# Attention of a vision transformer on one core: weighted values in two groups a turn, row maxima of five slots in halves

**Profile.** The page is one execution under the profiler, slowest core; times in us unless marked ns, Lnnn a source line. Parts: engine busy times, 40 slices in busy tenths (PEclk is TensorE's granted clock), DMA queues, the critical chain, the costliest instruction groups (busy, mean ns, idle before and its releaser), DMA issues. The chain is left out here.

```text
span 3685.9 us, 88052 instructions
## 1 busy us (share of the span) xinstructions
PE 3368.9 (91%) x29690; PEld 2588.6 (70%) x29690; DVE 2363.2 (64%) x6342; ACT 2062.0 (56%) x4044; POOL 2260.1 (61%) x2635
## 2 busy tenths in 40 slices
PE   7999999989999999999998999989798998878983
PEld 4577887767777677787776778768444886656762
DVE  2267777657777566777666777757796777765110
ACT  0156666646666665666665666667685653223331
POOL 0356664676666286666457666638695873464886
PEclk9999999999999999999999999999898999989997
DMA  6866675047667215667603666730111223132443
GB/s 220 268 111 126 129 130 99 8 88 132 128 126 131 48 36 109 125 129 129 118 9 72 125 127 129 130 62 2 47 37 28 76 76 49 52 86 55 68 62 33
DMA packets 456139, 342.51 MB, mean 93 GB/s; under 512 B 70659, under 2 KB 440171, under 8 KB 455659
## 3 DMA queue, kind: packets, MB, share of 16 engines
q1 hardware_dynamic: 404483, 275.92, 38.6%
q10 hardware_dynamic: 24224, 46.44, 3.7%
q0 software_dynamic: 27136, 16.42, 3.2%
HBM read 227.92 MB, written 109.29 MB: 91 GB/s over the span
## 5 line engine op out<-in xcount | busy, mean ns | idle before, releaser
L795 DVE TENSOR_REDUCE a_neg_max<-a_S 99x4 f32<-99x788 f32 x1024 | 1003.4, 980 | 487.3 <-PE a_S L346 483.6
L558 ACT ACTIVATE a_shared<-a_St 99x792 f32<-99x792 f32 (+1 forms) x1024 | 851.2, 831 | 639.1 <-PE a_St L363 627.9
L346 PE MATMUL a_S<-a_k_st,a_q_st 96*99 96x197 bf16 x4096 | 540.1, 254 | 39.4 <-DVE a_neg_max L795 39.4
L363 PE MATMUL a_St<-a_q_st,a_k_st 99*99 99x198 bf16 (+1 forms) x4096 | 529.7, 252 | 50.3 <-DMA a_q_st<-a_max_rows 33.4
L346 PEld LDWEIGHTS a_S<-a_k_st,a_q_st 96*99 96x99 bf16 x4096 | 391.3, 126 | 255.2 <-DVE a_neg_max L795 217.5
L382 PE MATMUL a_O<-a_shared,a_v_aug 99*32 99x198 f32 (+1 forms) x8192 | 465.8, 340 | 0.4
L363 PEld LDWEIGHTS a_St<-a_q_st,a_k_st 99*99 99x99 bf16 (+1 forms) x4096 | 391.5, 126 | 80.5 <-DMA a_q_st<-a_max_rows 38.8
L382 PEld LDWEIGHTS a_O<-a_shared,a_v_aug 99*32 99x32 f32 (+1 forms) x8192 | 247.2, 110 | 84.7 <-issue 1.9
L707 POOL CAST a_parts<-a_q_k 128x792 bf16<-128x792 f32 x128 | 108.1, 844 | 319.7 <-issue 281.9
L687 POOL CAST a_max_parts<-a_neg_max 99x32 bf16<-99x32 f32 x128 | 27.1, 212 | 408.1 <-DVE a_neg_max L795 408.1
L498 PEld LDWEIGHTS a_O<-a_w,a_shared 128*99 128x99 f32 x2048 | 243.5, 167 | 40.8 <-issue 23.2
(11 more groups left out here) (271 smaller groups left out, 7314.1 us busy)
## 6 DMA issues: line engine op xcount, KB each, us to landing
a_shared<-in_x ACTq DMA_DIRECT2D x64, 594.0 KB, 4.9
spill_q<-a_parts SPq DMA_DIRECT2D x384, 99.0 KB
spill_k<-a_parts SPq DMA_DIRECT2D x384, 99.0 KB
a_k_st<-spill_k SPq DMA_DIRECT2D x128, 297.0 KB
a_q_st<-spill_q SPq DMA_DIRECT2D x128, 297.0 KB
a_k_st<-spill_k SPq DMA_DIRECT2D x128, 198.0 KB
a_q_st<-spill_q SPq DMA_DIRECT2D x128, 198.0 KB
a_k_st<-spill_k SPq DMA_DIRECT2D x128, 99.0 KB
```

Source lines behind the costliest of these rows:

```text
L346: mm = nc.tensor.matmul(S[0:TC, j // 2, j % 2 * TB:j % 2 * TB + NTOK], q_st[p % 4][0:SPLIT, head, b * TB + c * TC:b * TB + (c + 1) * TC], ...
L363: mm = nc.tensor.matmul(St[0:keys, j // 2, j % 2 * TB:(j % 2 + 1) * TB], k_st[p][:, head, first:first + keys], q_st[p][:, head, b * TB:(b ...
L558: nc.scalar.activation(probs[0:keys, u % 4, :].rearrange("p (x t) -> p x t", x=2), St[0:keys, :, 0:2 * TB], ACT.Exp).then_inc(s["probs"], 1)
L795: nc.vector.tensor_reduce(out.rearrange("p (x y) -> p x y", x=2), S[0:TC, :, 0:2 * TB].rearrange("p x (y t) -> p x y t", y=2)[:, :, :, 0:N ...
```

**Old kernel.**

- time, median of 3 (range): 3684.76 us (3676.3 to 3685.69)
- the profiled execution: its time, its span: 3687.79 us, 3685.9 us
- busy over the span: PE 91%, PEld 70%, DVE 64%, ACT 56%, POOL 61%
- busy from 900 to 1000 us, inside one layer's attention: PE 98.84, PEld 79.79, DVE 75.23, ACT 67.95, POOL 66.01 us of 100
- granted TensorE clock there: 1.00 of full speed

**Task.**

```python
for i in range(DEPTH):
    y = layernorm(h, ln1_w[i], ln1_b[i])
    qkv = (y @ qkv_w[i] + qkv_b[i]).reshape(B, NTOK, 3, HEADS, hd)
    qkv = qkv.transpose(2, 0, 3, 1, 4)
    q, k, v = (qkv[0], qkv[1], qkv[2])
    attn = jax.nn.softmax(jnp.einsum('bhnd,bhmd->bhnm', q, k) * scale, axis=-1)
    o = jnp.einsum('bhnm,bhmd->bhnd', attn, v)
    o = o.transpose(0, 2, 1, 3).reshape(B, NTOK, DIM)
    h = h + (o @ proj_w[i] + proj_b[i])
    ...
```

**Modification.** The two `pv` groups of an image are issued one behind the other, after slots 0 and 4, where four single groups stood after slots 0, 2, 4 and 6. For this the weights have five places where there were four, and each exponential has its own place and its own `pv` to wait for. The row maxima of five of a pair's eight score groups (0, 2, 3, 4, 7) are taken in two instructions, one for each bank of S, and the semaphores count halves. The turned maxima and their copy come one slot earlier on TensorE and ahead of two row maxima and the norm on VectorE. The second pair of statistics (`bn(2)`) stands behind `o_norm`. v is split in two around slot 6, o's transposes move by a piece, and k is made in the bank M2 where it was made in M0.

```diff
+MAX_IN_HALVES = (0, 2, 3, 4, 7)
+PROBS_AT = (3, 0, 1, 4, 2, 0, 1, 4)
+PROBS_FREE = (-3, -1, 0, 0, -1, 1, 2, 2)
...
 def scores(l, i, p, even, u):
-                    wait(pe, s["row_max"], 8 * at(l, i) + u)
                     for j in range(4):
+                        if j % 2 == 0:
+                            wait(pe, s["row_max"], 16 * at(l, i) + 2 * u - 1 + j // 2)
...
-                    mm.then_inc(s["scores"], 1)
+                        if j % 2 == 1:
+                            mm.then_inc(s["scores"], 1)
...
 TensorE, attn
                     slot(0)
                     if last:
+                        pv(l, i - 1, p - 1, 1, 0)
                         pv(l, i - 1, p - 1, 1, 1)
...
                     slot(2)
-                    if now:
-                        pv(l, i, p, 0, 0)
...
-                    slot(3)
                     if last:
                         o_turn(l, i - 1, 1)
+                    slot(3)
...
-                    slot(4)
...
                         nc.tensor.matmul(M2[0:96, 0:TC], max_parts[:].rearrange("p k n -> p (k n)"), ident[:],
                                          start=True, stop=True).then_inc(s["max_turned"], 1)
+                    slot(4)
                     if now:
+                        pv(l, i, p, 0, 0)
                         pv(l, i, p, 0, 1)
                     slot(5)
...
+                        v(0)
                     slot(6)
-                    if now:
-                        pv(l, i, p, 1, 0)
-                    slot(7)
+                    if live(3):
+                        v(2).then_inc(s["v"], 1)
                     if now:
                         o_turn(l, i, 0)
+                    yield
+                    slot(7)
...
+                            wait(pe, s["max_copied"], at(l, i + 2))
+                            to = M2
+                        nc.tensor.matmul(to[:, 0:PW], m.wk, yT[(p + 1) % 4][:], start=True, stop=True).then_inc(s["k"], 1)
...
 VectorE, row_max
+                    if u in MAX_IN_HALVES:
+                        for x in range(2):
+                            wait(dve, s["scores"], 16 * at(l, i) + 2 * u + x + 1)
+                            nc.vector.tensor_reduce(out[:, x, :], of[:, x], AX.X, ALU.max,
+                                                    negate=True).then_inc(s["row_max"], 1)
...
 VectorE, attn
                     if then:
                         row_max(l, i + 2, p + 2, 0)
-                    if live(6):
-                        bn(2)
-                    if then:
-                        row_max(l, i + 2, p + 2, 1)
                     yield
-                    if last:
-                        o_norm(l, i - 1, 1)
                     if nxt:
                         wait(dve, s["max_turned"], at(l, i + 2))
                         wait(dve, max_rd[(p + 1) % 2], 48 * (even + (p + 1) // 2))
                         nc.vector.tensor_copy(max_rows[(p + 1) % 2][:], M2[0:96, 0:TC]).then_inc(s["max_copied"], 1)
                     if then:
+                        row_max(l, i + 2, p + 2, 1)
+                    if last:
+                        o_norm(l, i - 1, 1)
+                    if live(6):
+                        bn(2)
+                    if then:
                         row_max(l, i + 2, p + 2, 2)
```

More of the change, by code:

```diff
@@ L187, in layers_phase @@
         probs, gl0, gl1, m_xn0, m_xn1, m_yT0, m_yT1, oT0, oT1, o_sb, o_n = places(
-            [(TC, 16 * TB), (128, 2 * PW), (128, 2 * PW), (TC, 4 * D), (TC, 4 * D), (128, PW), (128, PW),
+            [(TC, 20 * TB), (128, 2 * PW), (128, 2 * PW), (TC, 4 * D), (TC, 4 * D), (128, PW), (128, PW),
              (128, PW), (128, PW), (128, PW), (TC, 2 * D)])
-        probs, o_n = probs.rearrange("p (u t) -> p u t", u=4), o_n.rearrange("p (c d) -> p c d", d=D)
+        probs, o_n = probs.rearrange("p (u t) -> p u t", u=5), o_n.rearrange("p (c d) -> p c d", d=D)
         gl = [x.rearrange("p (h t) -> p h t", h=2) for x in (gl0, gl1)]
@@ L383, in pv @@
                                                   v_aug[p % 4][0:keys, 2 * b + c, half * 4 + j, :],
-                                                  probs[0:keys, 2 * half + c, j * TB:(j + 1) * TB],
+                                                  probs[0:keys, PROBS_AT[4 * b + 2 * half + c], j * TB:(j + 1) * TB],
                                                   start=(c == 0), stop=(c == 1))
@@ L433, in attn @@
                         wait(pe, s["oT"], 2 * at(l, i - 1))
-                        wait(pe, s["k_f"], at(l, i + 5))
-                        peeled(i, ("v_aug", at(l, i + 3)), ("q_f", at(l, i + 4)))
+                        wait(pe, s["v_aug"], at(l, i + 3))
                         for t in range(4):
@@ L445, in attn @@
                         wait(pe, s["xn"], at(l, i + 6))
-                        wait(pe, s["max_copied"], at(l, i + 1))
-                        peeled(i, ("yT", at(l, i + 5)), ("m_yT", y(TURNED_PART)))
+                        wait(pe, s["k_f"], at(l, i + 5))
+                        peeled(i, ("yT", at(l, i + 5)), ("max_copied", at(l, i + 1)), ("m_yT", y(TURNED_PART)))
                         for t in range(4):
@@ L462, in attn @@
                         wait(pe, s["yT"], at(l, i + 6))
-                        peeled(i, ("max_copied", at(l, i + 1)), ("m_yT", y(MAXED_PART)))
+                        peeled(i, ("k_f", at(l, i + 5)), ("max_copied", at(l, i + 1)), ("m_yT", y(MAXED_PART)))
                         nc.tensor.matmul(M2[0:96, 0:TC], max_parts[:].rearrange("p k n -> p (k n)"), ident[:],
                                          start=True, stop=True).then_inc(s["max_turned"], 1)
+                    slot(4)
                     if now:
+                        pv(l, i, p, 0, 0)
                         pv(l, i, p, 0, 1)
@@ L470, in attn, with v @@
                         oT_turn(l, i - 1, 1)
+                    def v(t0):
+                        for t in (t0, t0 + 1):
+                            mm = nc.tensor.matmul(M0[0:TC, t * D:(t + 1) * D], yT[(p + 3) % 4][:, t * TC:(t + 1) * TC], m.wv,
+                                                  start=True, stop=True)
+                        return mm
                     if live(3):
@@ L473, in attn @@
                         peeled(i, ("h_done", at(l, i - 1)), ("k_f", at(l, i + 5)))
[L474 to L478, removed]
+                        v(0)
                     slot(6)
-                    if now:
-                        pv(l, i, p, 1, 0)
-                    slot(7)
+                    if live(3):
+                        v(2).then_inc(s["v"], 1)
                     if now:
                         o_turn(l, i, 0)
+                    yield
+                    slot(7)
                     if live(5):
                         wait(pe, s["yT"], at(l, i + 6))
-                        wait(pe, s["v_aug"], at(l, i + 4))
-                        peeled(i, ("q_f", at(l, i + 5)), ("k_f", at(l, i + 5)), ("h_done", at(l, i - 1)))
                         if isinstance(i, int) and i < 0:
+                            wait(pe, s["v_aug"], at(l, i + 4))
+                            wait(pe, s["q_f"], at(l, i + 5))
+                            wait(pe, s["k_f"], at(l, i + 5))
                             wait(pe, s["w_done"], l + 1)
-                        nc.tensor.matmul(M0[:, 0:PW], m.wk, yT[(p + 1) % 4][:], start=True, stop=True).then_inc(s["k"], 1)
+                            to = M0
+                        else:
+                            wait(pe, s["max_copied"], at(l, i + 2))
+                            to = M2
+                        nc.tensor.matmul(to[:, 0:PW], m.wk, yT[(p + 1) % 4][:], start=True, stop=True).then_inc(s["k"], 1)
                 def mlp(l, k, turned, maxed):
@@ L556, in exp @@
                     wait(act, s["scores_t"], 8 * at(l, i) + u + 1)
-                    wait(act, s["pv"], 4 * at(l, i) + u // 2 - 1)
-                    nc.scalar.activation(probs[0:keys, u % 4, :].rearrange("p (x t) -> p x t", x=2),
+                    wait(act, s["pv"], 4 * at(l, i) + PROBS_FREE[u])
+                    nc.scalar.activation(probs[0:keys, PROBS_AT[u], :].rearrange("p (x t) -> p x t", x=2),
                                          St[0:keys, :, 0:2 * TB], ACT.Exp).then_inc(s["probs"], 1)
@@ L581, in attn @@
                         wait(act, s["lo"], at(l, i + 4))
-                        nc.scalar.activation(q_k[:, 1, :], M0[:, 0:PW], ACT.Identity, bias=m.bk).then_inc(s["k_f"], 1)
+                        made = M0 if isinstance(i, int) and i <= 0 else M2
+                        nc.scalar.activation(q_k[:, 1, :], made[:, 0:PW], ACT.Identity, bias=m.bk).then_inc(s["k_f"], 1)
+                    if last:
+                        o_copy(l, i - 1, 1)
                     if now:
@@ L585, in attn @@
                     if last:
-                        o_copy(l, i - 1, 1)
+                        oT_copy(l, i - 1, p - 1, 0)
                     if now:
@@ L589, in attn @@
```

(29 more changed lines are left out.)

**Forecast.** TensorE was taken to set the attention turn of 14.54 us. Savings of 0.4 and 0.2 less 0.3 gave net 0.3 to 0.35 us, times 128 some 42 us: 3642 us, 8 times in 10 between 3585 and 3690.

**Outcome.** Run time went up by 0.57%.

| | before | after |
|---|---|---|
| time, median of 16 | 3684.79 us (3674.46 to 3700.9) | 3702.67 us (3694.6 to 3719.27) |
| ratio | | 1.0057, 95% interval 1.0042 to 1.0072 |
| span of the profiled execution | 3685.9 us | 3711.6 us |

The kernel became slower by 0.6%. Some 42 us less had been forecast. The profiled execution of after is one of its longer ones (25.7 us over that of before, where the medians lie 17.9 apart), so a single stretch of it is not read to the last microsecond.

What follows compares the result with a forecast made beforehand.

Steps and rivals of the forecast that it cites:

- Joining the weighted values saves about 0.4 us a turn: TensorE's attention turn: two groups side by side share one entry and one drain, 0.1 to 0.3 us for each of two joins.
- The wait for the maxima goes, 0.2 us a turn: Slot 0 waits for the maxima's DMA, 4.3 us in some 20.6 turns; copying the maxima a slot earlier removes it.
- The exponential's cycle gives 0.3 us back: With St single, about 1.5 us a slot: slots 5 and 7 stall 0.2 us each, others under 0.1; 0.3 a turn lost.
- The gain of a full turn times 128: Net gain of 0.3 to 0.35 us in each of 128 attention turns, some 42 us in all.
- The halves bring little by themselves and keep the light slots from stalling: Row maxima on VectorE: little gain alone, lighter slots kept from stalling; perhaps 0.15 us more each, 0.8 a turn, within idle time.
- The strongest way to the other side: Exponential's cycle 1.6 us in all five light slots, joins save nothing: 0.9 us stalls against 0.2 saved, near 3775 us.

**Why the prediction was wrong.**

Some 42 us less had been forecast, and the kernel took 17.9 us more (3702.67 against 3684.79). The main cause is that the wait for the row maxima stayed. The transfer that brings them to the operands of the transposed scores is issued behind 1.2 MB of loads on the same queue, and copying the maxima a slot earlier did not shorten the wait: full turns were 0.40 us longer than the shortest one on the average, and are 0.45 us longer now. With those loads issued behind the maxima, and nothing else changed, the kernel took 3654.23 us, some 43 less than the changed kernel (3697 us on that chip) and 22 less than the kernel before (3675.99).

With the wait still there, the gain was nearly gone, and what the change lost elsewhere decided the sign. In the profiles, the 25 turns in the middle of each layer, 100 full turns in all, went from 14.42 to 14.33 us each, 8.5 us less. The stretches in which a layer's first turns are interleaved with the last steps of the fully connected part ahead of it grew by 17.2 us, and the layers' ends, where the last three turns run out, by 12.5 us.

- **Joining the weighted values saves about 0.4 us a turn: held.** From transposed scores past a joined pair to the next scores it is 1.99 us, with a single group it was 1.27, and without a group it is 0.34. Two slots with one group each took 2.54 us and a joined pair with an empty slot takes 2.33, which is 0.42 us a turn for two joins.
- **The wait for the maxima goes, 0.2 us a turn: this step failed, in size and in direction.** The size came from 4.3 us of idle time on the row of the matmuls from 850 to 1150 us, some 20 turns, and that understates the wait: on the row of the weight loads (PEld) the same transfer was waited for 5.2 us. The turn with 0.31 us of wait ahead of the matmul was 0.52 us longer than the shortest (14.54 against 14.02), and over all full turns the excess was 0.40 us (14.42 against 14.02). And copying the maxima a slot earlier did not remove it: full turns are now 0.45 us longer than the shortest (14.33 against 13.88). The queue of the kernel before, in one turn:

```profile
902.28 1.44 SPq L305 DMA_DIRECT2D a_q_st<-spill_q  x3
906.39 1.84 SPq L290 DMA_DIRECT2D a_q_st<-a_max_rows  x3
```

  The maxima were issued 2.67 us after the last of the six stack loads had been (906.39 against 902.28 + 1.44). In the changed kernel they are issued 0.29 us after it (913.41 against 913.12), and there the loads ahead of them keep the DMA engines busy until 919 (a share of 1.06 from 911 to 919). Counted from each full turn's first GpSimd instruction for the maxima (median), they are issued after 2.0 us where it was 4.5, with the stack loads at 0.2 and 0.3: what the copy gained was spent behind the loads. With the loads issued behind the maxima the landing time fell from 5.2 us (median, 850 to 1150 us) to 2.1, the average full turn to 13.97 us and the kernel to 3654.23 us. No run gave the maxima a queue of their own, so whether another queue beside the loads would do as well is open. The Trainium skill (DMA: Bandwidth & Descriptors, section on queues, rings and completion order) says that each DMA engine takes the descriptors of one queue in ring order; the issue order and the landing times here agree.
- **The exponential's cycle gives 0.3 us back: held as a sum, not slot by slot.** The shortest turn lost 0.14 us where the joins saved 0.42, so 0.28 came back. As a wait for an exponential 0.21 of it is seen in a shortest turn of the changed kernel, in slot 6; slots 5 and 7, for which 0.2 of stall each had been forecast, take 1.33 and 1.37 us (901.37 to 902.70, 904.51 to 905.88) where their pieces need 1.29 and 1.34.

```profile
903.25 0.34 PEld L368 LDWEIGHTS a_St<-a_q_st,a_k_st 99*99 99x99 bf16 x4 [0.21 <-ACT a_shared L571]
```

- **The gain of a full turn times 128: this step failed too.** At a layer's end the exponential's cycle shows bare, and the change loses there. The last turns have no scores and few other pieces. Timeline of before in such a turn:

```profile
1249.36 0.54 PE L363 MATMUL a_St<-a_q_st,a_k_st 99*99 99x198 bf16 x4 [0.48 <-ACT a_shared L558]
...
1249.88 0.90 PE L382 MATMUL a_O<-a_shared,a_v_aug 99*32 99x198 f32 x16
...
1250.83 0.54 PE L363 MATMUL a_St<-a_q_st,a_k_st 99*98 99x198 bf16 x4
```

  and of after:

```profile
1254.27 0.54 PE L368 MATMUL a_St<-a_q_st,a_k_st 99*98 99x198 bf16 x4 [0.48 <-ACT a_shared L571]
...
1255.74 0.54 PE L368 MATMUL a_St<-a_q_st,a_k_st 99*99 99x198 bf16 x4 [0.31 <-ACT a_shared L571]
1256.21 1.59 PE L387 MATMUL a_O<-a_shared,a_v_aug 99*32 99x198 f32 x32
...
1257.73 0.54 PE L368 MATMUL a_St<-a_q_st,a_k_st 99*98 99x198 bf16 x4
```

  Transposed scores follow one another every 1.47 us here, released by the exponential. A single group fits into that for nothing (1249.36 to 1250.83 is 1.47); a joined pair does not (1255.74 to 1257.73 is 1.99). The turn between the last two maxima grew from 13.23 to 13.78 us in layers 0 and 2, and the way from the last maxima to the first sum behind them from 29.98 to 31.01 in layers 0 and 3. That is some 1.6 us a layer at the full clock, some 6 in the four. Some 8 more came behind the last maxima of layer 2, where the way took 39.07 us at a lower clock, and the turns ahead of the last two maxima gave 2 back, which makes the 12.5 us.
- **The turns at a layer's beginning: not in the prediction at all.** A turn is cut into four pieces on each engine, and in those stretches a step of other work stands between two pieces. The change moved slot 6 into TensorE's third piece and left VectorE's row maximum of it in the fourth, so that TensorE waited 1.26 us for it, twice in each of the three stretches between layers. With that boundary alone put back, these waits were gone, the granted clock there went from 0.92 to 0.96, 1.00 and 1.00, and the three stretches between layers went from 51.9, 50.8 and 52.0 us to 47.1, 44.4 and 44.4, though the whole time fell by 7 us only; on top of the moved loads the same edit was worth 18 us (3654.23 to 3636.25, on two chips whose kernels before lie 1 us apart).
- **The halves bring little by themselves and keep the light slots from stalling: held, with the second part under-rated.** The halves alone left the kernel before at 3674.33 us against 3676.95. With every row maximum whole the changed kernel took 3783.31 us, some 86 more. A pair of halves holds VectorE 1.04 us, against 0.98 whole, not the 0.15 us more that was allowed.
- **The strongest way to the other side** was put as a longer exponential cycle in the light slots and joins that save nothing. Neither occurred: the cycle is 1.47 us where it shows bare, and the joins save 0.42 a turn. The loss came by other ways.
- **The forecast time is nearly that of the repaired kernel, by other sizes.** With the loads behind the maxima and the boundary put back the kernel took 3636.25 us against 3676.95, 41 less. Its full turns are 0.43 us shorter than those before (13.99 against 14.42), of which 0.14 is the shortest turn's gain and the rest the wait, and 100 turns have them, where 0.3 to 0.35 times 128 had been forecast. That the two products agree is chance.

One more part is open in its size: the granted clock at the layers' ends. From 8 us after the last maxima of layer 2 on, the kernel before had the full clock for 24 us, and the changed one mostly the lower level (1.2 GHz). Windows of that place, before and then after:

```profile
1864.00:1888.00 24.00, 20.70 (x204) 15.50 (x197) 11.19 (x46) 17.51 (x38) 8.96 (x12) 1.00 0.01 2
```

```profile
1872.00:1896.00 24.00, 21.48 (x166) 15.73 (x166) 4.61 (x16) 11.17 (x23) 3.76 (x4) 0.58 0.00 1
```

The matmuls of a joined pair at 1872.89 take 2.89 us there, 1.59 at the full clock. In the turns just before, TensorE waited up to 1.01 us at a time for exponentials; the kernel before waited up to 0.75 at this place and kept the full clock. The end of that layer, from its fourth last maxima to the first sum behind them, takes 83.9 us in the changed kernel and that of layer 3 73.8. The Trainium skill (TensorE: Matmul & The Clock Gate, Part 1) says that the slow state is the default and that activity releases it; a clock that fell behind a row of waits agrees. It differs between executions: the changed kernel's ran from 3694.6 us at a mean clock of 0.968 to 3719.27 us at 0.960. No run held the clock and changed only the waits, so its share of the 17.9 us is not isolated.

**What to carry to other kernels.**

A small transfer that the next step waits for should be issued ahead of large ones on the same queue. When the producer is made earlier, look at what stands in the queue ahead of it; but turning the order pays only if the large one still arrives in time, as the kernel before showed with 200 us lost. A gain of one steady turn is multiplied only by the turns that have that turn's mix of work, and pieces that interleave with other work have to be cut at the same place on all engines. Work joined to save its entry and drain leaves the other slots emptier, and the next single buffer in line sets them: here S with its row maximum (86 us, had it stayed whole), and then St with its exponential.

**What was not expected of the hardware.**

A whole row maximum of 99x788 takes 980 ns and a half of 99x394 563 ns, but two halves behind one another take 1.04 us and not 1.13. Two groups of weighted values behind one another take 1.52 us (906.75 to 908.27) where one takes 0.83. Three loads of 6.2 KB issued behind 1.2 MB landed after 4.1 to 6.0 us, and after 2.0 to 2.2 us when issued ahead of it (850 to 1150 us of the two profiles).
